# Per-head products onto zero-padded centers, and two hand-overs between passes moved, in a one-core metaformer block

**Trace summary.** One profiled execution on the slowest core, in us unless ns is written; L12 is line 12 of the kernel. 1 busy time (PEld: TensorE's weight loads), 2 busy tenths in 40 slices (PEclk: granted clock), 3 DMA queues, 4 the chain that ended last, 5 costly groups with the idle time before them and its releaser, 6 DMA issues.

```text
span 3074.8 us, 62578 instructions
## 1 busy us (share of the span) xinstructions
PE 2920.0 (95%) x20790; PEld 2045.4 (67%) x20790; DVE 2711.2 (88%) x5906; ACT 2183.9 (71%) x4510; POOL 1775.7 (58%) x4154
## 2 busy tenths in 40 slices
PE   3999999999999999999999999999999999999984
PEld 2677777557777765677776567777765777776553
DVE  3788888889999989899999989999989999998976
ACT  1677777887777779677676977777789777777942
POOL 1566666336666653666666346666643666665342
PEclk9999999999999999999999999999999999999986
DMA  1011111002222210222221012222100222221034
GB/s 50 19 38 33 33 33 33 9 17 64 64 64 64 69 43 1 53 73 66 71 70 52 1 45 68 64 64 64 56 25 17 64 64 64 64 64 48 1 87 134
DMA packets 30933, 154.75 MB, mean 50 GB/s; under 512 B 6483, under 2 KB 6676, under 8 KB 30612
## 3 DMA queue, kind: packets, MB, share of 16 engines
q1 hardware_dynamic: 30612, 150.74, 17.7%
HBM read 76.06 MB, written 74.66 MB: 49 GB/s over the span
## 4 chain that ended last, share of the span: by engine, by line
POOL 41%; PE 33%; issue 19%; ACT 3%; DVE 3%; POOLq 0%; SPq 0%; DMA 0%; DVEq 0%
PE ps L1029 9%; PE ps L1078 8%; POOL eq L447 5%; PE ps L954 5%; POOL mo_x L389 5%; POOL mo_t L389 5%; POOL mo_x L381 3%; PE ps L918 2%; POOL cinv L441 2%; POOL mo_t L376 2%; PE ps L962 2%; PE ps L994 1%; POOL n2c L404 1%; PE ps L1012 1%; POOL csq L399 1%
## 5 line engine op out<-in xcount | busy, mean ns | idle before, releaser
L954 PE MATMUL ps<-wfT,xn 97*112 97x384 f32 x1792 | 727.7, 514 | 1.0 <-ACT sq L518 0.6
L1029 PE MATMUL ps<-tok,w1T 98*128 98x392 f16 x2880 | 614.5, 337 | 1.6 <-ACT turns L577 1.6
L518 ACT ACTIVATE sq<-ps 112x384 f32<-112x384 f32 x896 | 432.5, 490 | 224.6 <-PE ps L954 222.0
L770 DVE TENSOR_REDUCE hmax<-ps 128x1 f32<-128x392 f32 x720 | 393.6, 561 | 63.4 <-PE ps L1029 51.4
L1029 PEld LDWEIGHTS ps<-tok,w1T 98*128 98x128 f16 x2880 | 284.9, 99 | 204.1 <-issue 48.4
L954 PEld LDWEIGHTS ps<-wfT,xn 97*112 97x112 f32 x1792 | 282.4, 181 | 179.8 <-issue 53.2
L694 DVE TENSOR_REDUCE n<-sq 112x32 f32<-112x1536 f32 (+1 forms) x256 | 394.3, 1540 | 8.4 <-ACT sq L518 5.3
L574 ACT ACTIVATE turns<-ps,scale 128x1176 f32<-128x1176 f32 x240 | 367.6, 1532 | 41.5 <-DVE scale L790 36.6
L461 POOL CAST turns<-turns 128x392 f16<-128x392 f32 x240 | 169.3, 706 | 355.7 <-ACT turns L574 347.6
L485 ACT ACTIVATE xnT<-ps,mo_x 112x96 f32<-112x96 f32 x896 | 305.2, 455 | 63.7 <-POOL mo_x L391 63.6
L845 DVE SCALAR_TENSOR_TENSOR turns<-turns 128x1176 f16<-128x1176 f32 x240 | 333.5, 1390 | 0.0
(11 more groups left out here) (140 smaller groups left out, 6227.2 us busy)
## 6 DMA issues: line engine op xcount, KB each, us to landing
xbuf<-in_x SPq DMA_DIRECT2D x64, 588.0 KB, 4.8
out<-xbuf SPq DMA_DIRECT2D x64, 588.0 KB, 6.0
turns<-out SPq DMA_DIRECT2D x60, 588.0 KB, 6.4
out<-turns SPq DMA_DIRECT2D x60, 588.0 KB, 4.4
cst<-in_constants SPq DMA_DIRECT2D x1, 644.0 KB
tok<-in_L_ffn_W SPq DMA_DIRECT2D x2, 142.5 KB
wf<-in_L_conv_Wf SPq DMA_DIRECT2D x1, 144.0 KB
tok<-in_L_conv_Wv SPq DMA_DIRECT2D x1, 144.0 KB
```

Source lines behind the costliest of these rows:

```text
L518: nc.scalar.activation(sq[:, t, :], bank(2 + t % 2, TN, D), ACT.Square).then_inc(f_sq, 1)
L770: v.tensor_reduce(o, bank(6 + u % 2, 128, HT), AX.X, ALU.max, apply_absolute_value=True)\
L954: mm(bank(2 + t % 2, TN, D), xn[:, k % 2, t * TN:(t + 1) * TN], wfT[:, :], start=True, stop=True)\
L1029: ins = mm(dst, w1T[:, c * 128:(c + 1) * 128], tok[:, bass.ds(place, 1), part, s * HT:(s + 1) * HT].rearrange("p a n -> p (a n)"), start=p ...
```

**Starting point.**

| what | value |
|---|---|
| median of the timed runs | 3075.8 us |
| profiled execution, its own time | 3076.73 us |
| its span in the trace | 3074.8 us |
| TensorE matmul (PE) busy | 2920.0 us, 95% |
| VectorE (DVE) busy | 2711.2 us, 88% |
| ScalarE (ACT) busy | 2183.9 us, 71% |
| GpSimd (POOL) busy | 1775.7 us, 58% |
| granted TensorE clock, 1120 to 1130 us and 1130 to 1140 us (first pass to second) | 0.61 and 0.71 |
| granted TensorE clock, 1230 to 1240 us and 1240 to 1250 us (second pass to first) | 0.74 and 0.75 |
| granted TensorE clock, in the 80 us between those | 1.00 |

**Computes.**

```python
# x: (32, 96, 56, 56); 8 heads of 48 channels; folded 2x2, so each image gives 4 quarters of 28x28 = 784 tokens
def conv(x):                                   # on the layer-normed x
    v, f = x @ Wv.T + bv, x @ Wf.T + bf        # 96 -> 384 channels
    # per quarter and head: 16 centers, 4x4 average pools of f (and vc of v)
    sim = sigmoid(beta + alpha * cosine(centers, tokens))          # 16 x 784
    sim = sim * one_hot(argmax over the 16 centers)
    agg = (sim @ v + vc) / (sim.sum(-1) + 1.0)                     # the "shares": 16 x 48 per head
    return (sim.T @ agg, heads joined) @ Wp.T + bp
def ffn(t):                                    # on the layer-normed tokens
    h = quantize(t @ sign(W1).T + b1)          # one scale (the largest |h|) per group of 6 images, 5 groups
    h = gelu(h)
    return quantize(h @ sign(W2).T + b2)       # again one scale per group; images 30 and 31 stay zero
x = x + conv(ln(x));  x = x + ffn(ln(x))       # ffn over tokens
```

**Change tried.** The old 194-column product and its four VectorE steps (reciprocal, mask times reciprocal, first heads, second heads added) become two products of 97 columns, one per head of a pair, added in PSUM; each takes 32 columns of uT, of which the 16 of the other head are zeros, set once at the start. VectorE then needs the reciprocal and one multiplication, and that one stands ahead of the reduction of hidden tile 2 instead of behind it. At the end of a first pass the largest value is reduced inside the last quarter's step, ahead of the residual's second half, the second pass's first tile uses banks 3 to 5 instead of 0 to 2, and TensorE waits for `q_done` behind that tile instead of ahead of it. At the end of a second pass TensorE no longer waits for the outputs' largest value: that exchange moves into the next first pass, in TensorE ahead of the transposes of its first tokens of stage R, in VectorE ahead of their statistics.

```diff
-        uT = sb("uT", [C + 1, HM])
+        uT = sb("uT", [C + 1, HEADS, 2, CENTERS])
-        V = sb("V", [C + 1, 4, VN])              # VN = 2 * C + 2
+        V = sb("V", [C + 1, 4, 2, C + 1])
+            nc.gpsimd.memset(uT[:, :, :, :], 0.0).then_inc(pool_set, 1)
@@ ScalarE, gelu
-                    h = 3 * (k % 2)
+                    h = 3 - 3 * (k % 2)
@@ VectorE
+            def second_scale(g):
+                largest_of_row(2 * g, 1)
+                group_scale(2 * g, 1)
+
-            def stats(s, b0):
+            def stats(s, b0, g=0):
                 def step(k, q, place, use):
+                    if s == "t" and place == 0 and g > 0:
+                        second_scale(g)
                     done(dve, s + "_T", q)
@@
-                v.tensor_tensor(heads(uT[:, :]), heads(bank(4, C + 1, HM)),
+                v.tensor_tensor(uT[:, :, 0, :], heads(bank(4, C + 1, HM)),
                                 cenx[:, k % 4, :].unsqueeze(1).broadcast_to([C + 1, HEADS, CENTERS]), ALU.add)\
                     .then_inc(S["u_done"], 1)
@@
-                v.reciprocal(rden[:, :], bank(5, HM, 1, 2 * C)).then_inc(S["a_rden"], 1)
-
-            def factors(k, q, place, use):
+                v.reciprocal(rden[:, :], bank(5, HM, 1, C)).then_inc(S["a_rden"], 1)
+
+            def shares(k, q, place, use):
                 done(dve, "a_rden", q)
-                v.tensor_scalar(hmul[:, :], const("head_of_center"), rden[:, :], None, ALU.mult).then_inc(S["a_mul"], 1)
-
-            def first_heads(k, q, place, use):
-                done(dve, "a_mul", q)
-                v.tensor_scalar(a1[:, :], bank(5, HM, C), hmul[:, 0:1], None, ALU.mult).then_inc(S["a_half"], 1)
-
-            def second_heads(k, q, place, use):
-                done(dve, "a_half", q)
                 done(dve, "o_ps", q - 1)
-                v.scalar_tensor_tensor(aggp[:, :], bank(5, HM, C, C), hmul[:, 1:2], a1[:, :], ALU.mult, ALU.add)\
-                    .then_inc(S["a_done"], 1)
+                v.tensor_scalar(aggp[:, :], bank(5, HM, C), rden[:, :], None, ALU.mult).then_inc(S["a_done"], 1)
@@ h_largest
+                    if u1 == 2 * FC and place == GQ - 1:
+                        reached(dve, h_max, (q + 1) * (2 * FC))
+                        largest(hmax[:, :], 0, 128)
@@ attention(g, part) of VectorE
-                         (R, 1, h_largest(0, 2), FFN), (A, 1, denominators), (A, 1, factors), (A, 1, first_heads),
-                         (R, 1, h_largest(2, 3), FFN), (A, 1, second_heads), (R, 1, h_largest(3, 5), FFN),
+                         (R, 1, h_largest(0, 2), FFN), (A, 1, denominators), (A, 1, shares),
+                         (R, 1, h_largest(2, 3), FFN), (R, 1, h_largest(3, 5), FFN),
@@ group(g, part) of VectorE, ahead of and behind its second pass
-                reached(dve, h_max, g * (GQ * 2 * FC) + GQ * 2 * FC)
-                largest(hmax[:, :], 0, 128)
                 largest_of_row(2 * g + 1, 0)
                 group_scale(2 * g + 1, 0)
...
                 largest(ymax[:, :], 1, C)
-                largest_of_row(2 * g + 2, 1)
-                group_scale(2 * g + 2, 1)
@@ TensorE, to_tokens
-                        if isinstance(place, int) and place == 0 and not (isinstance(g, int) and g == 0):
+                        if place == 0 and g > 0:
+                            second_largest(g)
                             pe.wait_ge(g_eps, 2 * g)
@@ TensorE, project
-                for c in range(4):
-                    n = 2 * CENTERS
-                    ins = mm(ps[c * n:(c + 1) * n, 5, 0:VN], uT[:, c * n:(c + 1) * n], V[:, c, :], start=True, stop=True)
+                n, turned = 2 * CENTERS, uT[:, :, :, :].rearrange("c h s m -> c (h s m)")
+                for h in range(2):
+                    for c in range(4):
+                        ins = mm(ps[c * n:(c + 1) * n, 5, 0:C + 1], turned[:, (2 * c + h) * n - h * CENTERS:(2 * c + h + 1) * n - h * CENTERS],
+                                 V[:, c, h, :], start=h == 0, stop=h == 1)
@@ TensorE, group
+            def second_largest(g):
+                reached(pe, b_y, g * (2 * GQ))
+                column_to_row(2 * g, 1)
+                row_to_column(2 * g, 1)
+
...
-                        ins = hidden(bank(3 * (k % 2) + c, 128, HT), place, k % 2, c)
+                        ins = hidden(bank(3 - 3 * (k % 2) + c, 128, HT), place, k % 2, c)
                     ins.then_inc(bh_ps, 1)
                     if place == 0 and k == 0:
                         row_to_column(2 * g + 1, 0)
+                        done(pe, "q_done", g * GQ + (GQ - 1 + X))
...
-                done(pe, "q_done", g * GQ + (GQ - 1 + X))
+                reached(pe, h_max, g * (GQ * 2 * FC) + GQ * 2 * FC)
+                column_to_row(2 * g + 1, 0)
                 done(pe, "cos_done", g * GQ + (GQ - 1 + M))
                 done(pe, "t_done", g * GQ + (GQ - 1 + A))
-                reached(pe, h_max, g * (GQ * 2 * FC) + GQ * 2 * FC)
-                column_to_row(2 * g + 1, 0)
                 second_pass(pe, g, [(0, up), (3, down)])
-                reached(pe, b_y, g * (2 * GQ) + 2 * GQ)
-                column_to_row(2 * g + 2, 1)
-                row_to_column(2 * g + 2, 1)
+                reached(pe, b_high, g * (2 * GQ) + 2 * GQ)
```

More of the change, by code:

```diff
@@ L31 @@
 BTILES = 6
-VN = 2 * C + 2
 EPS_C, EPS_T, EPS_Q, QB = 1e-6, 1e-5, 1e-5, 128.0
@@ L36 @@
 LOADS = 14
-POOL_SETS = 6
+POOL_SETS = 7
 DVE_SUMS, DVE_SIGNS, DVE_ALL = 4, 20, 24
@@ L56, in shape_constants @@
     parts["head_of_row"] = np.stack([p < HD, (p >= HD) & (p < 2 * HD)], 1)
-    parts["head_of_center"] = np.stack([p // CENTERS % 2 == 0, p // CENTERS % 2 == 1], 1)
     parts["bias_part"] = np.stack([p == C, p == C + 1], 1)
@@ L106, in build @@
         sim = sb("sim", [TN, 2, T * HM])
-        uT = sb("uT", [C + 1, HM])
+        uT = sb("uT", [C + 1, HEADS, 2, CENTERS])
         rden = sb("rden", [HM, 1])
-        hmul = sb("hmul", [HM, 2])
-        a1 = sb("a1", [HM, C])
         aggp = sb("aggp", [HM, C])
@@ L179, in build @@
             n_square1 n_part1 n_slope1 n_curve1 n_factor1 n_inverse cos_done sig_done top_done eq_done
-            eqT_ps eqT_copied first_ps sim_done simT_ps0 simT_ps simT_copied0 simT_copied u_ps u_done a_ps a_rden a_mul a_half a_done o_ps0 o_ps t_done
+            eqT_ps eqT_copied first_ps sim_done simT_ps0 simT_ps simT_copied0 simT_copied u_ps u_done a_ps a_rden a_done o_ps0 o_ps t_done
             t_T t_stats t_sum t_dif t_half t_d2 t_v t_var t_rstd t_shift t_norm0 t_norm n_ps0 n_ps n_hi0 n_hi n_lo0 n_lo c_min final""".split()
@@ L626, in _ @@
                 step(v.tensor_scalar(wph[:, :, h, :], wpT, const("head_of_row", C)[:, h:h + 1], None, ALU.mult))
-            step(v.tensor_copy(V[:, :, 2 * C:VN], const("last_row", C + 1).unsqueeze(1).broadcast_to([C + 1, 4, 2])))
+            step(v.tensor_copy(V[:, :, :, C:C + 1].rearrange("c k h o -> c k (h o)"),
+                               const("last_row", C + 1).unsqueeze(1).broadcast_to([C + 1, 4, 2])))
             r, m = slice(C, C + 2), const("bias_part")
@@ L636, in _ @@
             for i in range(2):
-                step(v.tensor_copy(V[:, 2 * i:2 * i + 2, 0:2 * C],
-                                   bank(4 + i, C + 1, 4 * C).rearrange("c (k o) -> c k o", k=2)))
+                step(v.tensor_copy(V[:, 2 * i:2 * i + 2, :, 0:C],
+                                   bank(4 + i, C + 1, 4 * C).rearrange("c (k h o) -> c k h o", k=2, h=2)))
             step(v.tensor_copy(w1T[0:C, 0:G1 * GROUPS], bank(6, C, G1 * GROUPS)))
@@ L819, in attention @@
                 return [(M, 1, norms(TA, T)), (R, 1, n_low(0), FFN), (R, 1, n_low(1), FFN), (A, 1, summed),
-                         (R, 1, h_largest(0, 2), FFN), (A, 1, denominators), (A, 1, factors), (A, 1, first_heads),
-                         (R, 1, h_largest(2, 3), FFN), (A, 1, second_heads), (R, 1, h_largest(3, 5), FFN),
+                         (R, 1, h_largest(0, 2), FFN), (A, 1, denominators), (A, 1, shares),
+                         (R, 1, h_largest(2, 3), FFN), (R, 1, h_largest(3, 5), FFN),
                          (X, 1, pooled), (M, 1, cosine), (X, 1, centers), (A, 1, residual(0)),
                          (R, 1, h_largest(5, 6), FFN), (A, 1, residual(1)), (X, 1, center_floor),
-                         (A, 0, maxima), (X, 1, q_scaled), (R, 0, stats("t", 6), FFN),
+                         (A, 0, maxima), (X, 1, q_scaled), (R, 0, stats("t", 6, g), FFN),
                          (R, 0, scaled(g, part), FINAL), (X, 1, q_placed), (M, 0, norms(0, TA)),
@@ L861, in _ @@
                 group(g, "middle")
+            second_scale(GROUPS)
             pipeline(dve, GROUPS, "last", attention(GROUPS, "last"))
@@ L1095, in _ @@
                 group(g, "middle")
+            second_largest(GROUPS)
             pipeline(pe, GROUPS, "last", attention(GROUPS))
```

**Effect.** Change in run time: -0.33%.

The kernel after takes 3065.7 us (median of seven runs, 3064.4 to 3069.1) against 3075.8 us before. The ratio is 0.9967, with a 95% interval from 0.9958 to 0.9976, so the kernel is 10 us faster. The profiled execution of after has a span of 3062.7 us, 12.1 us under that of before.

The account below looks back on a forecast made before the run. The prediction took TensorE, streaming nearly without a gap in the steady first pass, as the bound. Its terms summed as 3075.8 + 18 - 8 - 11 - 5 = 3069.8, so about 3070 us, range 3046 to 3094.

Parts of the forecast that it names:

- The path in the steady quarter: Steady first pass: TensorE streams nearly without a gap, and VectorE, though 88% busy, still waits for it.
- VectorE's relief: Steady quarter: 0.56 us taken off VectorE mostly becomes waiting; 0.06 us a quarter allowed, 8 us saved over 128 quarters.
- The sixteen small products: Steady quarter, TensorE: up to 0.76 us instead of 0.54; 0.14 us a quarter taken, 18 us lost over 128 quarters.
- The ends of the second passes: Features start at once behind the last output product, clock still falling: 2.2 us at each of five meetings, 11 us saved.
- The ends of the first passes: Largest value ready sooner, but the centers' transpose still waits ahead of it: 1 us each, 5 us saved in all.
- The way to the other side: Small products cost the full 0.22 us, VectorE's lighter load yields nothing, meetings give only 10 us: 3094 us; no own chance.
- The other rival: If the clock stays up behind the second pass, some 25 us more are saved; no chance of its own given.

**Why the prediction was right or wrong.**

The measured cause comes first. The kernel went from 3075.8 to 3065.7 us because the five meetings of its passes (from the last center squares of a first pass over the second pass to the next center squares) became 15.4 us shorter in the profiled executions (677.4 to 661.9 us), and most of that is TensorE's clock: the time at half clock in the meetings fell from 99.0 to 71.7 us. With the new hand-overs alone the kernel took 3061.0 us against 3074.5 us before; with the new product alone it took 3076.9 us. And with the kernel before left as it was, but dead products (their results are read by nobody) put into TensorE's idle gaps at the end of each second pass, it took 3061.8 us: the waits stayed, the clock stayed up, and that alone was worth 12.7 us.

How much of the 15.4 us the clock brought is an estimate from two meetings of the same kernel before: one with 23.9 us of half clock took 137.2 us, one with 6.8 us took 130.2 us, so 1 us at half clock costs 0.41 us. For 27.3 us less that makes 11 us; the other 4 us are work that really starts sooner. The Trainium skill, in "TensorE: Matmul & The Clock Gate", part 1, says that the low clock is TensorE's default state and that activity releases it. The traces agree: the granted clock was 0.5 behind the waits at the ends of the passes, and behind the second passes it was 1.0 once the gaps there were filled.

- **The total.** About 3070 us was forecast, with faster as the likeliest outcome; 3065.7 us was measured, inside the range of 3046 to 3094 us, which is almost five times as wide as the change. 16 us were forecast for the meetings and 15.4 us measured there, but mostly for another reason than the one given; that this part came out so near is luck.
- **The path in the steady quarter.** The prediction held that TensorE streams nearly without a gap and sets the quarter. That was right: the product done twice made the quarter 0.32 us longer for 0.34 us more on TensorE, while 0.56 us of dead work on VectorE left it at 18.69 us.
- **VectorE's relief, 8 us saved.** It brought nothing in the steady quarter. The wait of its reductions for TensorE grew from 51 to 120 us over the kernel, and the quarter stayed as long as it was. The prediction saw that the relief stands ahead of a wait and still allowed 0.06 us a quarter without a row for it.
- **The sixteen small products, 18 us lost.** This term was mis-sized: their busy time is 0.54 us, as that of the eight wide ones, and with the product alone changed the quarter stayed at 18.67 us. The kernel after has 18.69 us, 2 to 3 us over the kernel; so small a difference can't be put down to the product, as the dead products at the ends of the second passes, which no steady quarter holds, also came with 18.68 us. The prediction doubled the busy time of eight products of 97 columns (0.38 us). But such a row holds, once for the whole group, the time in which its last product runs out, and the next work starts under it: eight, sixteen and thirty-two such products took 0.38, 0.54 and 0.88 us. Eight more products cost 0.54 - 0.38 = 0.16 us, not 0.38. The two products also move the same number of columns, 8 x 194 = 16 x 97. The Trainium skill's page "TensorE: Matmul & The Clock Gate", part 2, says that the drain of one matmul overlaps the fill of the next. The trace agrees, with 0.47 us from start to start where the row says 0.54 us.
- **The ends of the second passes, 11 us saved at 2.2 us each.** The failing step is the reason given for it: that the features can start at once behind the last output products, with the clock expected to fall as before. At four of the five ends the features do start sooner (at the fifth, ahead of the last quarters, the exchange stayed where it was and nothing was saved), but that is worth little. At a meeting where the clock was up behind the second pass in the kernel before, and at one in the kernel with the new hand-overs alone, the transposes that feed stage R came 5.11 and 4.74 us behind the last output products, only 0.37 us sooner, since the second scale sets them and its exchange became 0.69 us longer on VectorE. From the last output product to the next center squares the five meetings became 8.0 us shorter (122.0 to 114.0 us in sum). At 0.37 us each the sooner transposes make 1.5 us of that at the four meetings, and the rest came with the clock: behind the second pass of the second meeting it stood at half for 3.4 us instead of 10.2 us, and that stretch fell from 25.5 to 21.9 us. The fourth, which had no half clock there before, got 3.4 us of it and became 1.0 us longer.
- **The ends of the first passes, 5 us saved.** The wait of the centers' transpose was rightly seen as staying (1.44 us before, 1.78 us after). From the last reduction of a hidden tile to the first scale the five meetings became 5.0 us shorter together, which is the number forecast. But a part of it is the clock too, which the prediction left out here: at the second meeting six hidden products in this stretch took 1.16 us where they had taken 2.17 us. The second pass then also starts at full clock sooner, which gave another 2.4 us from the first scale to its last output product.
- **The rivals.** The way to the other side, full cost of the product and poor meetings, was right in one point: VectorE's relief did yield nothing in the steady quarter. The other rival, 25 us more if the clock stays up behind the second pass, was met in part, as the clock still fell at each meeting, but the time at half clock in the meetings went down by 27.3 us; and its price was too high. With dead products the clock did stay up there, and the five stretches from the last output product to the next center squares became 16.5 us shorter in sum.

That the clock rises sooner because the gaps are shorter or better filled is shown for the ends of the second passes, by the dead products. At the ends of the first passes it is only argued from the traces of before and after; nothing was run for that place alone.

**What to carry to other kernels.**

Where one engine sets the pace, ask first whether a step stands ahead of a wait for that engine: two VectorE steps of 0.56 us a quarter together were worth nothing in the steady quarter here. Price more products of a kind by the distance between starts, or by the difference of two groups of unequal size, and not by scaling the busy time of a group. And when an idle stretch of TensorE between two phases is judged, add what the low clock costs behind it (here 0.41 us for each us at 1.2 GHz): behind a second pass it was worth 4.6 us, where the sooner start of the work was worth 0.4 us, and dead products in the gaps bought as much as reordering the work.

**What the runs showed of the hardware.**

Dead products in idle gaps would be expected to cost nothing at best; with five of them at the end of each second pass (0.65 us each: two took 1.46 us, one 0.81 us) the kernel became 12.7 us faster.

The second pass has two rhythms at the same clock. In 34 of the 35 second passes of the seven traces a half quarter takes 2.08 us nearly throughout; in one, of the kernel with VectorE's dead steps, the pass took 110.4 us instead of 104, with the granted clock at 1.00 in the window below. Windows of 40 us in two second passes of that kernel (PE, PEld, DVE, ACT, POOL busy, clock):

```profile
600.00:640.00 40.00, 38.60 (x222) 22.66 (x220) 40.00 (x56) 39.95 (x55) 34.36 (x19) 1.00 0.01 1
1160.00:1200.00 40.00, 40.00 (x233) 23.76 (x230) 40.00 (x58) 40.00 (x60) 13.45 (x19) 1.00 0.00 1
```

GpSimd's 19 conversions took 34.4 us in the one and 13.5 us in the other. In the timeline of the slow pass a row of two of them covers 3.79 us, beside VectorE's conversion and subtraction; in the other pass each lasts 0.71 us:

```profile
600.83 3.79 POOL L460 CAST turns<-turns 128x392 f16<-128x392 f32 x2 [0.59 <-ACT turns L573]
```

What sets the rhythm at the start of a pass was not tried.
